# Cross attention of a decoder layer: minima over 800 keys, PSUM scores in two double-bank units, heads 0 and 1 through one bank

**Profiler page.** How to read it: one execution, slowest core, us unless ns; L and a number is a source line. 1 busy time by engine, 2 the same in 40 slices (tenths; PEclk the granted TensorE clock), 3 DMA queues, 4 the chain that set the end, 5 groups by cost and what they waited for, 6 DMA issues and landing times. The chain is left out here.

```text
span 2165.8 us, 29066 instructions
## 1 busy us (share of the span) xinstructions
PE 1758.4 (81%) x9640; PEld 834.5 (39%) x9640; DVE 1452.4 (67%) x3924; ACT 1135.1 (52%) x1434; POOL 823.9 (38%) x542
## 2 busy tenths in 40 slices
PE   5889878878878878888787578999999984399990
PEld 4556522222322232223222244433333333288880
DVE  5232389999899999999993768888888815011112
ACT  1221115878777877887888225666656670022220
POOL 3056143666566656665666441101010002400005
PEclk9999967999999999999998779999999995699995
DMA  5966144353322432242210142110100011155534
GB/s 158 107 223 243 49 128 119 84 169 106 87 78 70 114 86 70 72 115 75 78 31 1 51 139 60 42 37 19 33 20 10 1 46 56 43 204 200 183 135 117
DMA packets 138248, 197.99 MB, mean 91 GB/s; under 512 B 15266, under 2 KB 108842, under 8 KB 138111
## 3 DMA queue, kind: packets, MB, share of 16 engines
q1 hardware_dynamic: 133758, 185.21, 29.4%
q0 software_dynamic: 4352, 11.09, 1.7%
HBM read 157.73 MB, written 39.69 MB: 91 GB/s over the span
## 5 line engine op out<-in xcount | busy, mean ns | idle before, releaser
L592 PE MATMUL pT<-k_mem,qm_mem 115*128 115x400 bf16 (+5 forms) x1112 | 379.5, 356 | 94.8 <-DVE xnT L750 69.7
L617 PE MATMUL pS<-qm_mem,k_mem 115*128 115x512 bf16 (+2 forms) x1472 | 427.1, 370 | 3.2 <-ACT probsT_mem L695 1.1
L705 ACT ACTIVATE probsT_mem<-probsT_mem 128x1024 f32<-128x1024 f32 (+1 forms) x416 | 415.5, 1052 | 0.0
L750 DVE CUSTOM_DVE_ANT_0 pT<-pT,k_mem 128x400 f32<-128x400 f32 (+1 forms) x688 | 395.8, 606 | 21.7 <-PE pT L592 21.5
L632 PE MATMUL pV<-probsT_mem,v_aug 128*17 128x512 f32 (+4 forms) x2944 | 370.6, 575 | 13.6 <-ACT probsT_mem L705 12.2
L888 POOL TENSOR_TENSOR probsT_mem<-probsT_mem,x_mem 128x1024 f32<-128x1024 f32 x128 | 303.1, 2368 | 163.2 <-ACT probsT_mem L693 158.2
L695 ACT ACTIVATE probsT_mem<-pS 128x1024 f32<-128x1024 f32 (+3 forms) x320 | 273.2, 896 | 151.0 <-PE pS L617 80.5
L693 ACT ACTIVATE probsT_mem<-pS 128x1024 f32<-128x1024 f32 (+1 forms) x208 | 213.0, 1024 | 158.0 <-PE pS L617 157.7
L592 PEld LDWEIGHTS pT<-k_mem,qm_mem 115*128 115x128 bf16 x1112 | 101.8, 98 | 413.8 <-DVE xnT L750 230.3
L888 POOL TENSOR_TENSOR probsT_mem<-probsT_mem,xnT 128x1024 f32<-128x1024 f32 (+1 forms) x80 | 189.2, 2365 | 111.5 <-ACT probsT_mem L693 107.0
L592 PE MATMUL pM<-k_mem,qm_mem 115*128 115x400 bf16 (+4 forms) x552 | 197.2, 357 | 42.4 <-DVE xnT L750 33.8
(11 more groups left out here) (222 smaller groups left out, 2374.0 us busy)
## 6 DMA issues: line engine op xcount, KB each, us to landing
k_mem<-in_L_ffn_fc_w SPq DMA_DIRECT2D x32, 1024.0 KB, 8.2
k_mem<-mask SPq DMA_DIRECT2D x64, 400.5 KB, 3.2
k_mem<-mask SPq DMA_DIRECT2D x64, 400.0 KB, 3.2
k_mem<-in_mask_1x1xSxS_fk SPq DMA_DIRECT2D x16, 800.5 KB, 4.5
mask<-k_mem SPq DMA_DIRECT2D x16, 800.5 KB, 4.3
xnT<-mask SPq DMA_DIRECT2D x48, 256.0 KB, 3.5
qm_mem<-cq_parts SPq DMA_DIRECT2D x112, 64.0 KB, 2.9
k_mem<-fk_parts SPq DMA_DIRECT2D x112, 64.0 KB, 2.3
```

The costliest lines, as they stand in the source:

```text
L592: pe.matmul(y_bank(k)[:, 0:w], st.q[0:CROWS, n % 3, r, tq * P:(tq + 1) * P], st.keys[0:CROWS, GH * g + r, start:start + w], start=True, st ...
L617: mm = pe.matmul(pS[0:rows, r, 0:QB - off], st.keys[0:CROWS, GH * g + r, kt * P:kt * P + rows], st.q[0:CROWS, n % 3, r, off:QB], start=Tru ...
L705: act.activation(out, out, ACT.Exp, scale=-1.0).then_inc(st.probs, 1)
L750: dve.tensor_tensor_reduce(scores, scores, mask, 1.0, FAR, ALU.add, ALU.min, out)\
```

**Old kernel.**

| what | before |
|---|---|
| time, median of 3 runs | 2167.06 us (2166.48 to 2168.41) |
| profiled execution, time and span | 2167.46 us, span 2165.8 us |
| PE busy | 1758.4 us, 81% of the span |
| DVE busy | 1452.4 us, 67% |
| ACT busy | 1135.1 us, 52% |
| POOL busy | 823.9 us, 38% |
| minima of stage B (L750), all 1024 | 395.8 + 203.6 us, mean of one 606 ns |
| mask additions on POOL (L888), 208 | 303.1 + 189.2 us, mean 2368 and 2365 ns |
| mask additions on DVE (L767), 208 | 156.5 + 98.0 us, mean 1223 and 1224 ns |
| ACT copies of two heads (L693), 208 | 213.0 us, mean 1024 ns |
| ACT copies of one bank, 512 wide (L716, in the stretch from 600 to 1300 us) | mean 580 to 581 ns (single ones 0.57 to 0.60 us) |
| one matmul of a chunk (L617) | mean 370 ns |

**Reference program.**

```python
B, Sq, _ = q.shape                                   # q: layernorm(x), 2048 rows; k, v: ctx, 1601 rows
qh = _split_heads(q @ Wq + bq)
kh = _split_heads(k @ Wk + bk)
vh = _split_heads(v @ Wv + bv)
logits = jnp.einsum('bhqd,bhkd->bhqk', qh, kh) / jnp.sqrt(jnp.asarray(DEPTH, dtype=jnp.float32))
logits = logits + mask * NEG_INF_SCALE
attn = jax.nn.softmax(logits, axis=-1)
out = jnp.einsum('bhqk,bhkd->bhqd', attn, vh)
out = out.transpose(0, 2, 1, 3).reshape(B, Sq, D_MODEL)
return out @ Wo + bo
```

**Change tried.** In stage B the pieces of 400 keys become two pieces of 800 and 801 keys, each written by two matmuls into a unit of two neighbouring PSUM banks and read by one minimum. There are two such units, and they take the four banks of pS; the shifts, the turned masks, the heads and the projection go through the same two units. The chunks' scores move to the three banks that the units of before had: heads 2 and 3 in the two banks of pT, heads 0 and 1 one after the other in the single bank pM, so that a chunk has three parts in place of two, and ScalarE copies one head at a time. In the slots of the last block VectorE adds the mask to all parts, and ScalarE's copies and GpSimd's additions are left out there. The exponentials of the two pairs are put at two places of the slot. Stage C keeps its sizes and its banks. The diff, cut to what matters:

```diff
                 self.lead, self.lag = (2, 1) if causal_keys else (3, 2)
+                self.units, self.unit_banks = (3, 1) if causal_keys else (2, 2)
+                self.parts = 2 if causal_keys else 3
+                self.y_num = {"score": 1, "turn": 1, "shifts": GH // self.unit_banks, "heads": 1,
+                              "headsT": 2 // self.unit_banks, "project": 2 // self.unit_banks}
                 self.keys_len = S if causal_keys else SC
...
                 if self.masked:
-                    return [(0, 400), (400, 400), (800, 400), (1200, 401)]
+                    return [(0, 800), (800, 801)]
...
-            def by_pool(self, slot, pair):
-
-                return pair == 0
-
-            def pool_count(self, slot, pair):
-
-                return sum(self.by_pool(s, p) for s in range(slot + 1) for p in range(2) if (s, p) <= (slot, pair))
-
-            def dve_count(self, slot):
-
-                return sum(not self.by_pool(s, 1) for s in range(slot + 1))
+            def heads_of(self, part):
+
+                return (2 * part, 2 * part + 1) if self.causal_keys else ((0,), (2, 3), (1,))[part]
+
+            def by_dve(self, slot, part):
+
+
+                return part == 1 or slot >= self.first[-2]
+
+            def dve_count(self, slot, part):
+
+                return sum(self.by_dve(s, p) for s in range(slot + 1) for p in range(3) if (s, p) <= (slot, part))
+
+            def copy_count(self, slot, part):
+
+                return sum(not self.by_dve(s, p) for s in range(slot + 1) for p in range(3) if (s, p) <= (slot, part))
...
                 if self.masked and slot:
-                    yield "probs", slot - 1
+                    yield "probs", (slot - 1, 1)
                 yield from (("score", item) for item in self.quarter(slot, 1))
                 yield "chunk", 1
                 yield from (("score", item) for item in self.quarter(slot, 2))
+                if self.masked:
+                    yield "chunk", 2
+                    if slot:
+                        yield "probs", (slot - 1, 0)
                 if slot >= self.lag:
                     yield "values", slot - self.lag
...
-                    if self.masked and k in (32, 48):
-                        yield 0, "turn", k // 16 - 2
+                    if self.masked and k in (16, 24):
+                        yield 0, "turn", k // 8 - 2
...
-                    yield self.chunks, "probs", self.chunks - 1
+                    yield self.chunks, "probs", (self.chunks - 1, 1)
+                    yield self.chunks, "probs", (self.chunks - 1, 0)
...
-        def y_bank(k):
+        def y_bank(st, k):
+            if st.masked:
+                return pS_flat[:, k % 2 * 2 * BANK:(k % 2 + 1) * 2 * BANK]
             return (pT[:, 0, :], pT[:, 1, :], pM[:, :])[k % 3]
 
+        def part_bank(st, part):
+
+            if st.masked:
+                return pT[:, :, :] if part == 1 else pM[:, :].unsqueeze(1)
+            return pS[:, 2 * part:2 * part + 2, :]
+
         def y_claim(pe, st, y):
 
             k = y.next()
-            if k >= 3:
-                pe.wait_ge(st.y_free[k % 3], k // 3)
+            if k >= st.units:
+                pe.wait_ge(st.y_free[k % st.units], k // st.units)
...
                     k = y_claim(pe, st, y)
-                    pe.matmul(y_bank(k)[:, 0:w], st.q[0:CROWS, n % 3, r, tq * P:(tq + 1) * P],
-                              st.keys[0:CROWS, GH * g + r, start:start + w], start=True, stop=True)\
-                      .then_inc(st.y_full, 1)
+                    for at in range(0, w, BANK):
+                        end = min(at + BANK, w)
+                        mm = pe.matmul(y_bank(st, k)[:, at:end], st.q[0:CROWS, n % 3, r, tq * P:(tq + 1) * P],
+                                       st.keys[0:CROWS, GH * g + r, start + at:start + end], start=True, stop=True)
+                    mm.then_inc(st.y_full, 1)
...
                     if slot and not st.masked:
                         pe.wait_ge(st.probs, 2 * (slot - 1) + what + 1)
-                    elif slot and st.by_pool(slot - 1, what):
-                        pe.wait_ge(st.copied, st.pool_count(slot - 1, what))
-                    elif slot:
-                        pe.wait_ge(st.dve_added, st.dve_count(slot - 1))
-                    for r in (2 * what, 2 * what + 1):
-                        mm = pe.matmul(pS[0:rows, r, 0:QB - off], st.keys[0:CROWS, GH * g + r, kt * P:kt * P + rows],
+                    elif what == 1 and slot:
+                        pe.wait_ge(st.dve_added, st.dve_count(slot - 1, 1))
+                    elif what != 1 and (slot or what):
+                        last = (slot, 0) if what == 2 else (slot - 1, 2)
+                        if st.by_dve(*last):
+                            pe.wait_ge(st.dve_added, st.dve_count(*last))
+                        else:
+                            pe.wait_ge(st.copied, st.copy_count(*last))
+                    for b, r in enumerate(st.heads_of(what)):
+                        out = part_bank(st, what)[:, b, :]
+                        mm = pe.matmul(out[0:rows, 0:QB - off], st.keys[0:CROWS, GH * g + r, kt * P:kt * P + rows],
                                        st.q[0:CROWS, n % 3, r, off:QB], start=True, stop=not diagonal)
                         if diagonal:
-                            mm = pe.matmul(pS[:, r, 0:P], causal[:, S - P:S], ident_bf[:, :], start=False, stop=True)
+                            mm = pe.matmul(out[:, 0:P], causal[:, S - P:S], ident_bf[:, :], start=False, stop=True)
                     mm.then_inc(st.scores, 1)
...
                 if kind == "shifts":
                     pe.wait_ge(st.split, 4 * (what + 1))
                     for r in range(GH):
-                        k = y_claim(pe, st, y)
+                        at = r % st.unit_banks * BANK
+                        if at == 0:
+                            k = y_claim(pe, st, y)
                         for tq in range(TQ):
-                            mm = pe.matmul(y_bank(k)[SHIFT_AT:SHIFT_AT + SHIFTS, tq * P:(tq + 1) * P],
+                            out = y_bank(st, k)[:, at + tq * P:at + (tq + 1) * P]
+                            mm = pe.matmul(out[SHIFT_AT:SHIFT_AT + SHIFTS, :],
                                            st.min_parts[:, what % 2, GH * tq + r, 0:SHIFTS], ident_bf[:, :],
                                            start=True, stop=True, tile_position=(0, SHIFT_AT))
-                        mm.then_inc(st.y_full, 1)
+                        if at == (st.unit_banks - 1) * BANK:
+                            mm.then_inc(st.y_full, 1)
...
-                elif kind == "chunk" and (st.causal_keys or st.by_pool(slot, what)):
+                    act.activation(mask_turned(kt)[0:rows, :], y_bank(st, k)[0:rows, 0:QB], ACT.Copy)\
+                       .then_inc(st.y_free[k % st.units], 1)
+                elif kind == "chunk" and (st.causal_keys or not st.by_dve(slot, what)):
                     n, kt = st.chunk(slot)
                     off, rows = st.offset(n, kt), st.rows(kt)
-                    out = st.probs_of[0:rows, slot % 4, 2 * what:2 * what + 2, off:QB]
+                    heads = st.heads_of(what)
+                    out = st.probs_of[0:rows, slot % 4, heads[0]:heads[-1] + 1, off:QB]
+                    scores = part_bank(st, what)[0:rows, :, 0:QB - off]
                     if slot >= 4:
                         act.wait_ge(st.values, slot - 3)
-                    act.wait_ge(st.scores, 2 * slot + what + 1)
+                    act.wait_ge(st.scores, st.parts * slot + what + 1)
                     if st.masked:
-                        act.activation(out, pS[0:rows, 2 * what:2 * what + 2, :], ACT.Copy).then_inc(st.copied, 1)
+                        act.activation(out, scores, ACT.Copy).then_inc(st.copied, 1)
                     else:
-                        act.activation(out, pS[0:rows, 2 * what:2 * what + 2, 0:QB - off], ACT.Exp, scale=-1.0)\
-                           .then_inc(st.probs, 1)
+                        act.activation(out, scores, ACT.Exp, scale=-1.0).then_inc(st.probs, 1)
                 elif kind == "probs":
-                    n, kt = st.chunk(what)
-                    for pair in (1, 0):
-                        out = st.probs_of[0:st.rows(kt), what % 4, 2 * pair:2 * pair + 2, :]
-                        if st.by_pool(what, pair):
-                            act.wait_ge(st.pool_added, st.pool_count(what, pair))
-                        else:
-                            act.wait_ge(st.dve_added, st.dve_count(what))
-                        act.activation(out, out, ACT.Exp, scale=-1.0).then_inc(st.probs, 1)
+                    at, pair = what
+                    n, kt = st.chunk(at)
+                    out = st.probs_of[0:st.rows(kt), at % 4, 2 * pair:2 * pair + 2, :]
+                    if pair == 1:
+                        act.wait_ge(st.dve_added, st.dve_count(at, 1))
```

(103 more changed lines are left out.)

37 lines of the change are left out of this document (18 added, 19 removed).

**Predicted.** VectorE was taken to set the pace of the first fifteen cross-attention blocks. Minima save 57 us, less 6 for mask turns and 9 for shifts: 42 us less, 2125 us predicted, range 2100 to 2152 us.

**Outcome.** The edit saved 1.1% of the run time.

The changed kernel took 2142.9 us (median of 4, 2140.78 to 2143.39), the kernel before 2166.77 us in the same comparison: a ratio of 0.9887, with a 95% interval of 0.9870 to 0.9904, or 24 us less. The profiled executions have spans of 2139.2 and 2165.8 us.

The account below looks back on a forecast made before the run.

Parts of the forecast that it names:

- the sum: Whole kernel: 57 - 6 - 9 = 42 us less; faster by over 0.2% given a chance of 0.89.
- VectorE sets the pace: Cross attention, first fifteen blocks: VectorE, busy 189.8 of 200 us, sets the pace; a slot repeats every 3.76 us.
- Halving the minima saves 57 us: Cross attention: 512 minima at 0.95 us replace 1024 at 0.53, 486 instead of 543 us on VectorE's path.
- The turned masks cost 2 us in each of three blocks, by ScalarE's copies: Three blocks turning masks: ScalarE's two one-head copies, about 0.49 us each, don't hide there; about 2 us each, 6 in all.
- The shifts let VectorE run dry 0.6 us longer in each block: 15 blocks: shifts hold both units for a copy of about 0.9 us each; VectorE idles about 0.6 us longer, 9 in all.
- The last block comes out level: Last block, without minima: ScalarE's 2.8 us before; afterwards VectorE adds 2.35 us and waits about 0.4 us, so level.
- The way to a slower kernel, heads 0 and 1 in series through one bank: Matmuls and copies in series with exponentials: slot 3.9 us instead of 3.76, about 27 us more, 2194 us; slower: chance 0.06.

**Why the sum had the right sign and too large a gain.**

The measured outcome, 24 us less (2166.8 to 2142.9 us, a ratio of 0.9887 with an interval of 0.9870 to 0.9904), is a gain of about 50 us (an estimate from the plain blocks) from fewer and wider minima, of which about 25 us were given back by the turned mask tiles, because each of them takes one of only two PSUM units out of the rotation. The forecast was 42 us less, 2125 us, with a range from 2100 to 2152.

**VectorE sets the pace: right.** It was busy 189.8 of 200 us in the kernel before, and the plain blocks of the cross attention shortened as VectorE's work did, most of them from 50.48 to 47.33 us.

**Halving the minima saves 57 us: nearly right.** The estimate took 0.95 us for a minimum of 800 keys. VectorE's timeline of the changed kernel where it doesn't wait:

```profile
917.59 0.98 DVE L792 CUSTOM_DVE_ANT_0 pS<-pS,k_mem 128x800 f32<-128x800 f32 x1
918.50 0.14 DVE L792 DVE_READ_ACCUMULATOR2_ANT xnT<- 128x1 f32 x1
918.50 1.02 DVE L792 CUSTOM_DVE_ANT_0 pS<-pS,k_mem 128x800 f32<-128x800 f32 x1
...
920.58 0.98 DVE L792 CUSTOM_DVE_ANT_0 pS<-pS,k_mem 128x800 f32<-128x800 f32 x1
921.49 0.13 DVE L792 DVE_READ_ACCUMULATOR2_ANT xnT<- 128x1 f32 x1
921.49 1.02 DVE L792 CUSTOM_DVE_ANT_0 pS<-pS,k_mem 128x801 f32<-128x801 f32 x1
...
922.44 1.02 DVE L792 CUSTOM_DVE_ANT_0 pS<-pS,k_mem 128x801 f32<-128x801 f32 x1
```

From 921.49 to 922.44 it is 0.95 us. Two minima of 400 took 2 x 0.53 = 1.06 us, so each pair saves 0.11 us. A plain block has 32 pairs (32 x 0.11 = 3.5 us) and became 3.15 us shorter; 16 times that is 50 us, an estimate: the three blocks with a norm became only 2.1 us shorter each. The 400 further elements took 0.42 us, 1.05 ns each. The Trainium skill, in Vector Engine (DVE) Microarchitecture Reference, section 5.2 (Measured stream behaviour on trn2), gives built-in operations 1.0417 ns for a column and about 75 ns for an instruction. The slope agrees; what remains here after 800 x 1.05 ns = 0.84 us, 0.95 - 0.84 = 0.11 us, is for the minimum with the read of its accumulator behind it.

**The turned masks cost 2 us in each of three blocks, by ScalarE's copies: this is the step that failed, in size and in mechanism.** The blocks that turn mask tiles take 56.01 us, 8.7 us more than plain ones, where the kernel before needed 2.2 us more (52.71 to 50.48). So in place of becoming 3.1 us shorter they became 3.3 us longer: 6.5 us each, 19 us for the three. The first block turns tiles too. VectorE waited 12.2 us there in place of 5.3, and the stretch up to its end came out 0.6 us longer instead of shorter. Of these 6.9 us 5.6 are nine waits of 0.49 to 0.72 us like those of the other blocks; most of the rest lies at the start of the block, where the shifts, the three extra rows of the queries made from the minima, hold both units. Together the turns give back 25 us (19.4 + 5.6). The share of the first block is read from its trace alone, as no run took its turns away.

What costs is the unit, not the work. With the turns reduced to a quarter of their transposes and of the width of their copies, but still claiming their units, the kernel took 2142.2 us and the block 55.96 us. With ScalarE's copies kept in full, without a unit, transposes or loads, it took 2118.7 us and the block 48.01 us, so the copies alone cost 0.7 us a block. With nothing of these turns left it took 2118.9 us and the block 47.34 us. The loads alone were not taken away, but the run with a quarter of the work has them all, and the kernel before has them too, with 2.2 us more for the block. The chain of events is plain in the trace: matmuls go into unit A, a turn takes unit B, and the next matmuls need A again, which VectorE is just reading. They can start only when it has finished, and VectorE stands idle until they are through, 0.51 to 0.72 us, 12 times in a block, 7.6 us in all where a plain block has none of these waits. The 0.14 us read of the accumulator ahead of each, which the next minimum otherwise overlaps, comes on top:

```profile
933.49 1.00 DVE L792 CUSTOM_DVE_ANT_0 pS<-pS,k_mem 128x800 f32<-128x800 f32 x1
934.40 0.14 DVE L792 DVE_READ_ACCUMULATOR2_ANT xnT<- 128x1 f32 x1
935.26 1.00 DVE L792 CUSTOM_DVE_ANT_0 pS<-pS,k_mem 128x801 f32<-128x801 f32 x1 [0.72 <-PE pS L616]
...
939.93 1.00 DVE L792 CUSTOM_DVE_ANT_0 pS<-pS,k_mem 128x801 f32<-128x801 f32 x1 [0.61 <-PE pS L616]
```

This is the timeline of VectorE in block 11, about one wait a slot. With three units of one bank a turn left two for the minima, and leaving the same 39 turns out of the kernel before made each of the three blocks 2.2 us shorter and the whole kernel 1.4 us by the medians (2166.6 to 2165.2 us, ratio 0.9982 to 1.0001, so 4 us at most), because the blocks behind them grew. Moving the turn within the slot didn't help (2145.8 and 2141.7 us): behind the first minima its transposes wait for a unit in their turn, and TensorE, in order, comes 0.40 us late with the scores that VectorE's addition needs.

There is no third unit to be had without giving something up. By the Trainium skill, PSUM — Partial Sum Buffer, section Specifications (TRN2), a partition has 8 banks of 512 float32 values. In this kernel two double-bank units take four, heads 2 and 3 two, heads 0 and 1 one and the output accumulation one. The tiles and matmuls in the trace fit that: no matmul is wider than 512.

**The shifts let VectorE run dry 0.6 us longer in each block: not seen.** They hold both units, but a plain block has one wait of 1.15 us for TensorE there, and had one of 1.0 us before. The 9 us that were put on this did not come.

**The last block comes out level: nearly.** VectorE's three additions and the single bank set the pace there:

```profile
1140.50 0.69 DVE L810 TENSOR_TENSOR probsT_mem<-pM,x_mem 128x512 f32<-128x512 f32 x1 [0.58 <-PE pM L646]
...
1143.51 0.69 DVE L810 TENSOR_TENSOR probsT_mem<-pM,xnT 128x512 f32<-128x512 f32 x1 [0.58 <-PE pM L646]
```

A slot takes 3.01 us, with 0.58 us of waiting where 0.4 had been forecast, and took 2.80 before under ScalarE's copies and exponentials. The whole block is 0.9 us longer. 13 slots would give 2.7 us; a part of the difference is that the kernel before ended this block at a lower granted clock, and its last eight value matmuls took 1.91 us against 1.05. The projection behind it became 3.4 us shorter (19.5 to 16.1 us), which the forecast did not have. This is not the work of the larger units: its 16 matmuls took 6.63 us at a granted clock of 0.55 before and 3.72 us at 1.00 after, and in the changed kernel without the 39 turns, with the same units, 6.59 us at 0.56. So as far as the forecast goes it is luck. Without it the 26.6 us between the two profiled executions would be about 3 us less, an estimate from the 6.63 and 3.72 us.

**The way to a slower kernel, heads 0 and 1 in series through one bank, did not come.** In plain blocks VectorE waits for nothing but the shifts. The two copies and two exponentials of a slot fit into its time, with ScalarE busy 169 of 200 us.

**What to carry to other kernels.**

When buffers are made larger and fewer, go through everything that passes through them, not only the main user. Where the main user needs two in flight to hide its fill, and there are two, another claim can expose a whole fill, however little work it does: here 13 turns left 12 waits and made a block 8.7 us longer, about 0.67 us a turn. Not every claim does. That of a block's heads, whose unit VectorE itself reads for 0.68 us, left no wait in the plain blocks. A claim's price then is the wait that it leaves behind, not the time of its own instructions: cutting the work to a quarter changed nothing, taking away the claim with its transposes and loads gave 24 us.

**What the runs showed that was not expected.**

Waits by position can be misleading in a rotation: with the turn one step later in the slot, VectorE's waits for its minima fell from 8.7 to 4.0 us in a block, and 4.2 us of waits for other matmuls came up in their place, with 0.8 us more for the block in all (56.01 to 56.79 us).

Taking 39 turns out of the kernel before shortened the blocks that held them by 2.2 us each and lengthened each block behind them, by 3.3, 2.5 and 0.9 us. In the first two of these, 2.1 us are four multiplications of the norm on VectorE that took 3.46 in place of 1.38 us and ended with an addition of GpSimd that had started beside them (592.03 and 591.88 us). So a shift in time by a few us can bring two engines' instructions together that missed each other before. The rest stays open.

A whole-kernel time also holds what TensorE's clock does behind the changed stage. Leaving out the 39 turns of the changed kernel ended the cross attention 27.2 us earlier, and the time fell by 24.0 us, as the part behind it became 5.8 us longer in the profiled execution, 2.9 us of that in 16 matmuls (3.72 us at a granted clock of 1.00, 6.59 us at 0.56). In the last block ahead of them TensorE had been busy 26.5 of 36.3 us and 26.5 of 36.2 us, so this share does not tell the two cases apart.
